# Attention loops of a graph network: order of VectorE's work, and how GpSimd fetches its row numbers

### Which function is being tuned?

```python
def gatv2_layer(x, Wl, bl, Wr, br, att, bias, src, dst, n):
    xl = (x @ Wl + bl).reshape(n, H, C)
    xr = (x @ Wr + br).reshape(n, H, C)
    e = jax.nn.leaky_relu(xl[src] + xr[dst], NEG_SLOPE)
    logits = jnp.einsum('ehc,hc->eh', e, att)
    m = jax.ops.segment_max(logits, dst, num_segments=n)
    ...
    p = jnp.exp(logits - jax.lax.stop_gradient(m)[dst])
    denom = jax.ops.segment_sum(p, dst, num_segments=n)
    alpha = p / (denom[dst] + 1e-16)
    out = jax.ops.segment_sum(xl[src] * alpha[:, :, None], dst, num_segments=n)
    return out.mean(axis=1) + bias
```

### Which lines change?

On VectorE, a step's rows' product now stands ahead of the addition of the sums of two steps before. In the bodies that do both logits and sums, the number of the block for the next addition is loaded between `weighted` and `over_channels` of the step before; the first steps of a body load it just before the addition. On GpSimd, the copy of six numbers for three steps is gone: each gather is followed by the copy of the one column that the same gather of the next step needs. A gather waits for its numbers and for its free slot, no longer for `oht_done` or `r_done`.

```diff
@@ -58,6 +58,7 @@
 ZS = SELF + NS
 QS = NS // J + SELF
 AGGS = NS + GROUPS + 1
+NUMBERS = 2 * NS + 2
 AHEAD = 8
 WIDE = 8 + 8 * 5
 
@@ -467,6 +468,10 @@
 
                 pool.sem_inc(passed, 1)
 
+            def number(k, s, t):
+
+                nc.gpsimd.tensor_copy(idx[:, s, t:t + 1], srci[:, bass.ds(k, 1), t]).then_inc(idx_done, 1)
+
             pool.sem_inc(idx_done, AHEAD)
             pool.sem_inc(xp_done, AHEAD)
             pool.wait_ge(s_seq, 96)
@@ -475,28 +480,24 @@
                 pool.wait_ge(x_new, l + 1)
                 then()
                 nc.gpsimd.memset(acc[:], 0.0).then_inc(acc_done, 1)
+                for t in range(2):
+                    number(0, 0, t)
                 pool.wait_ge(tab_new, 16 * (l + 1))
                 then()
                 with pool.Fori(0, GROUPS) as g:
                     with pool.Fori(0, BODIES // 2) as i:
                         k0 = (g * BODIES + i * 2) * S6
-                        for a in range(0, 2 * S6, 3):
-
-                            nc.gpsimd.tensor_copy(idx[:, a:a + 3, :], srci[:, bass.ds(k0 + a, 3), :]).then_inc(idx_done, 1)
-                            pool.wait_ge(idx_done, AHEAD + ((l * GROUPS + g) * BODIES + i * 2) * 2 + a // 3 + 1)
-                            for s in range(a, a + 3):
-
-                                pool.wait_ge(front_done, AHEAD + l * ZS + k0 + s + 1 - S6)
-                                pool.wait_ge(xs_done, AHEAD + l * NS + k0 + s + 1 - S6)
-                                for t in range(2):
-                                    if t == 0:
-                                        pool.wait_ge(oht_done, AHEAD + l * NS + k0 + s + 1 - 3)
-                                    else:
-                                        pool.wait_ge(r_done, AHEAD + l * ZS + k0 + s + 1 - 8)
-                                    then()
-                                    nc.gpsimd.indirect_dma_start(
-                                        out=xg[:, s % S6, t, 96:128], out_offset=None, in_=table,
-                                        in_offset=bass.IndirectOffsetOnAxis(ap=idx[:, s, t:t + 1], axis=0)).then_inc(gat[s % S6], 16)
+                        for s in range(2 * S6):
+
+                            pool.wait_ge(front_done, AHEAD + l * ZS + k0 + s + 1 - S6)
+                            pool.wait_ge(xs_done, AHEAD + l * NS + k0 + s + 1 - S6)
+                            for t in range(2):
+                                pool.wait_ge(idx_done, AHEAD + l * NUMBERS + (k0 + s) * 2 + t + 1)
+                                then()
+                                nc.gpsimd.indirect_dma_start(
+                                    out=xg[:, s % S6, t, 96:128], out_offset=None, in_=table,
+                                    in_offset=bass.IndirectOffsetOnAxis(ap=idx[:, s, t:t + 1], axis=0)).then_inc(gat[s % S6], 16)
+                                number(k0 + s + 1, (s + 1) % (2 * S6), t)
 
                 pool.wait_ge(f_g, l + 1)
                 then()
@@ -524,7 +525,7 @@
 
                 pool.wait_ge(pa_done, HELD + k + 3 - S6)
                 nc.gpsimd.tensor_copy(idx[:, 3 * half:3 * half + 3, :], srci[:, bass.ds(k, 3), :]).then_inc(idx_done, 1)
-                pool.wait_ge(idx_done, AHEAD + LAYERS * GROUPS * BODIES * 2 + k // 3 + 1)
+                pool.wait_ge(idx_done, AHEAD + LAYERS * NUMBERS + k // 3 + 1)
 
             pool.wait_ge(tab_new, 16 * (LAYERS + 1))
             pool.wait_ge(l1_go, 1)
@@ -1143,8 +1144,11 @@
                     pg[:, 2 * j:2 * j + 2, bass.ds(c, 1), :].rearrange("p e o h -> p e (o h)").unsqueeze(3).to_broadcast([P, 2, H, C1]),
                     ALU.mult).then_inc(px_done, 1)
 
-            def add_sums(l, g, k, r):
-                b = v.value_load(brow[0:1, bass.ds(k, 1)], min_val=0, max_val=BLOCKS - 1)
+            def block_at(k):
+                return v.value_load(brow[0:1, bass.ds(k, 1)], min_val=0, max_val=BLOCKS - 1)
+
+            def add_sums(l, g, k, r, b):
+
                 v.wait_ge(agg_done, AHEAD + l * NS + k + 1)
                 v.wait_ge(acc_done, AHEAD + l * AGGS + 2 + g + k)
                 sums = acc[:, bass.ds(b, 1), :].rearrange("p o a -> p (o a)")
@@ -1154,10 +1158,13 @@
                 k0 = (g * BODIES + i) * S6
                 for s in range(S6):
                     r = s % 2
-                    if b and (s > 1 or not starts_group):
-                        add_sums(l, g - 1, k0 - GS + s - 2, r)
+                    adds = b and (s > 1 or not starts_group)
                     if b:
                         weigh_rows(l, g - 1, i, k0 - GS + s, s)
+                    if adds and not a:
+                        add_sums(l, g - 1, k0 - GS + s - 2, r, block_at(k0 - GS + s - 2))
+                    if adds and a:
+                        add_sums(l, g - 1, k0 - GS + s - 2, r, block_at(k0 - GS + s - 2) if s == 0 or (starts_group and s == 2) else ahead)
                     if a and s == J:
                         chunk_logits(l, g, i, 0)
                     if a and s == 0 and not starts_group:
@@ -1166,6 +1173,9 @@
                         one_hot_t(l, g, i, k0 + s + 5, s + 5)
                     if a:
                         weighted(l, k0 + s, r)
+                    if b and a and s + 1 < S6 and (s > 1 or not starts_group):
+                        ahead = block_at(k0 - GS + s - 1)
+                    if a:
                         over_channels(l, k0 + s, r, (g * BODIES + i) * 2 + s // J, s // J, s % J)
 
             def dve_group(l, g, a, b):
@@ -1176,8 +1186,8 @@
                 if a:
                     chunk_logits(l, g, BODIES - 1, 1)
                 if b:
-                    add_sums(l, g - 1, g * GS - 2, 0)
-                    add_sums(l, g - 1, g * GS - 1, 1)
+                    add_sums(l, g - 1, g * GS - 2, 0, block_at(g * GS - 2))
+                    add_sums(l, g - 1, g * GS - 1, 1, block_at(g * GS - 1))
 
             def early_places(l, g, steps):
                 for s in steps:
```

### What does the profiler show before the change?

How to read it: one execution, slowest core, us unless ns; L and a number is a source line. 1 busy time by engine, 2 the same in 40 slices (tenths; PEclk the granted TensorE clock), 3 DMA queues, 4 the chain that set the end, 5 groups by cost and what they waited for, 6 DMA issues and landing times. The chain is left out here.

```text
span 8893.4 us, 171925 instructions
## 1 busy us (share of the span) xinstructions
PE 6469.4 (73%) x27124; PEld 4778.3 (54%) x27125; DVE 6631.4 (75%) x13114; ACT 3690.4 (41%) x12703; POOL 4039.2 (45%) x4588
## 2 busy tenths in 40 slices
PE   0777777776467777777646777777764688888887
PEld 0455545554445554555444555455544577777776
DVE  7577777777357777777735777777773899999998
ACT  0244444444124544444512444444451344444443
POOL 1555545550165554555116555455511445445454
PEclk7799989999579999999957999989995555555555
DMA  2111111110011111111001111111100111111112
GB/s 92 31 29 28 32 26 28 29 28 7 6 30 29 29 31 27 28 29 28 7 6 30 29 28 31 27 29 28 29 7 11 31 28 29 28 28 29 28 29 26
DMA packets 219584, 242.26 MB, mean 27 GB/s; under 512 B 74765, under 2 KB 200718, under 8 KB 219022
## 3 DMA queue, kind: packets, MB, share of 16 engines
q1 hardware_dynamic: 95630, 166.58, 6.1%
q0 software_dynamic: 123776, 74.17, 5.8%
HBM read 227.26 MB, written 13.20 MB: 27 GB/s over the span
## 5 line engine op out<-in xcount | busy, mean ns | idle before, releaser
L497 POOL DMA_INDIRECT xg<-table,idx x2880 | 2830.7, 983 | 2496.9 <-issue 1396.1
L604 PE MATMUL psum<-px,oh 128*128 128x272 f32 x5760 | 1748.0, 428 | 838.1 <-issue 341.4
L589 PE MATMUL psum<-wz,xt 128*128 x6072 | 1959.5, 417 | 180.5 <-ACT lin L800 77.0
L604 PEld LDWEIGHTS psum<-px,oh 128*128 128x128 f32 x5760 | 1010.1, 195 | 1312.0 <-issue 1020.9
L589 PEld LDWEIGHTS psum<-wz,xt 128*128 128x128 f32 x6072 | 1010.0, 202 | 683.0 <-issue 314.4
L731 PE MATMUL psum<-w2e,xt 65*128 65x256 f32 x1920 | 1083.4, 668 | 315.4 <-issue 121.1
L1140 DVE TENSOR_TENSOR px<-xs,pg 128x528 f32 (+1 forms) x1440 | 1032.4, 717 | 202.7 <-issue 167.2
L780 ACT ACTIVATE dist<-iota_f,ndloc 128x128 f32<-128x128 f32 x2880 | 998.7, 394 | 442.1 <-PE psum L604 189.7
L1151 DVE TENSOR_TENSOR acc<-acc,psum 128x272 f32 x1440 | 629.8, 437 | 682.1 <-issue 559.6
L1121 DVE TENSOR_REDUCE lr<-u 128x16 f32<-128x512 f32 x1518 | 1037.3, 685 | 124.6 <-DVE u L1113 82.6
L1113 DVE SCALAR_TENSOR_TENSOR u<-psum,atts 128x512 f32<-128x512 f32 x1518 | 1038.9, 684 | 95.8 <-PE psum L591 64.8
(11 more groups left out here) (270 smaller groups left out, 7710.2 us busy)
## 6 DMA issues: line engine op xcount, KB each, us to landing
dr<-dlocs SPq DMA_DIRECT2D x480, 192.0 KB
xg<-table,idx POOLq DMA_INDIRECT x3840
at<-w_rows SPq DMA_DIRECT2D x160, 192.0 KB
fl<-flags SPq DMA_DIRECT2D x30, 576.2 KB
flags<-fl SPq DMA_DIRECT2D x10, 576.2 KB, 3.2
table<-xn SPq DMA_DIRECT2D x3, 784.0 KB, 3.6
xp<-keys SPq DMA_DIRECT2D x5, 385.0 KB, 4.3
u<-keys SPq DMA_DIRECT2D x5, 385.0 KB, 4.5
```

The costliest lines, as they stand in the source:

```text
L497: nc.gpsimd.indirect_dma_start(out=xg[:, s % S6, t, 96:128], out_offset=None, in_=table, in_offset=bass.IndirectOffsetOnAxis(ap=idx[:, s, ...
L589: pe.matmul(out_z, xt[:, r, e * P:(e + 1) * P], wz[:, bass.ds(l, 1), :].rearrange("p o z -> p (o z)"), start=True, stop=False)
L604: last = pe.matmul(agg_ps(r), oh[:, r, e, :], px[:, r, e, :], start=(e == 0), stop=(e == 1))
```

### What were the times without the change?

| | before |
|---|---|
| time, median of 3 runs | 8910.49 us (8901.90 to 8915.74) |
| profiled execution, its own time | 8895.32 us |
| its span in the trace | 8893.4 us |
| TensorE matmul busy | 6469.4 us, 73% |
| VectorE busy | 6631.4 us, 75% |
| ScalarE busy | 3690.4 us, 41% |
| GpSimd busy | 4039.2 us, 45% |
| granted TensorE clock, mean | 0.782 of full speed |

### Did it help?

The kernel now needs 0.76% more time.

| | before | after |
|---|---|---|
| time, median of 10 runs each | 8903.09 us (8894.19 to 8917.96) | 8970.98 us (8951.00 to 8994.57) |
| ratio to before, 95% interval | | 1.0076 (1.0063 to 1.0089) |
| span of the profiled execution | 8893.4 us | 8962.4 us |
| VectorE busy | 6631.4 us | 6556.0 us |
| GpSimd busy | 4039.2 us | 4673.8 us |

The kernel is 0.8% slower. The gaps that the change went for did shrink. These are the two VectorE groups and GpSimd's two in the page after: count, then busy time and mean of one, then the idle time of the engine just before them.

What follows compares the result with a forecast made beforehand. VectorE and TensorE were taken to set the attention loops' pace together. From 8903.09 us before, 0.30 us a step, 390 us, was to come off, with nothing for earlier gathers: 8520 us, range 8340 to 8740.

Steps and rivals of the forecast that it cites:

- VectorE's gaps: Attention steps: idle 0.38 us before the block sum and 0.16 us before the rows' product; at most 700 us removable.
- the 3.1 us that TensorE was thought to hold them to: Attention steps: TensorE, its next-step gates coming after the weighted product, has little room below 3.1 us.
- 0.30 us a step, 390 us: Attention steps: expected gain out of 0.54 us, as part of the load may show and loop heads keep gaps.
- found room: GpSimd in the attention steps: its work costs 2.9 us a step, under the new 3.2 us.
- gathers by free slots start earlier: GpSimd's gathers in the attention steps: an earlier start gains nothing, since TensorE rarely waits for them.
- The rival: GpSimd's copies in attention: 0.65 us each if most meet VectorE, step 3.78 us, about 9300 us; slower end 0.09.

Runs made afterwards that it cites:

- VectorE's part alone: Kernel before with only VectorE's new order, product first and the load moved, GpSimd's section as before: 8822.02 us, ratio 0.9915.
- GpSimd's part alone: Kernel before with only the change's GpSimd section, column copies and gathers by free slots, VectorE in its old order: 8896.91 us, ratio 0.9995.

### Why was the prediction wrong?

**The outcome and its cause.** Forecast were 8520 us; measured were 8970.98 us, a ratio of 1.0076. The kernel is slower because its gathers lost their two waits for VectorE: with only these put back into the changed kernel it took 8788.93 us, 0.9870 of before, and in the 1269 steps counted in each trace (those whose products run beside logits) the stops of ScalarE of over 4 us fell from 110 to 46. In the stop looked at here ScalarE, TensorE and VectorE stood still together while GpSimd gathered on. By the two ratios (1.0076 / 0.9870 = 1.0209) the free-slot rule costs about 2.1% (1.9% where the copies for three steps are kept, 1.0101 / 0.9915), more than the rest of the change brings.

**VectorE's gaps: the mechanism was right.** The forecast was that the product and the moved load hide 0.38 and 0.16 us of idle time in a step, 700 us at most. Without gathers the old order took 8585.02 us and the new one 7935.26: 650 us, or 0.50 us in each of 1296 steps. The median step fell to 2.48 us and the mean to 2.80, below the 3.1 us that TensorE was thought to hold them to. That 0.30 of the 0.54 us would be won was thus too cautious where no gathers run.

**The step that failed first: that 0.30 us a step, 390 us, would stay.** With the gathers in place, VectorE's part alone brought 77 us (8898.70 to 8822.02 us). The sum counted gaps on one engine and took the rest of the step as given. In place of the gaps came steps in which ScalarE, TensorE and VectorE stop together: 341 of 1269 took over 4 us, for 78 in the kernel before. That the gathers bring them is shown: without gathers 24 were left, and none over 5 us.

The traces also show where a stop begins. With VectorE's part alone, 305 of 1056 recorded semaphore updates of TensorE's sums came over 1 us after their matmul's modelled end; in the whole change it was 443 of 969, in the kernel before 53 of 834, and without gathers none of 1242 (new order) or 1269 (old). VectorE's register instructions took over 0.6 us 532, 410 and 71 times in the same three kernels, and never over 0.34 us without gathers. So beside the gathers the signal of a finished matmul often comes late, and VectorE's register instructions run slow; by which path a gather does this no run tells.

The forecast had compared GpSimd's work with the length of a step, found room, and not asked what a gather does to the others while it runs. The trace before had a hint: from 1615.06 to 1622.35 us six gathers ran with pauses of 0.30 us, and there two steps took 4.3 and 5.2 us instead of 3.2, with VectorE idle ahead of instruction after instruction:

```profile
1620.82 0.71 DVE L1140 TENSOR_TENSOR px<-xs,pg 128x528 f32 x1 [1.00 <-issue]
1622.20 0.29 DVE L1108 TENSOR_SCALAR oht<-dr,iota_p 128x256 bf16<-128x256 bf16 x1 [0.67 <-issue]
1623.63 0.69 DVE L1113 SCALAR_TENSOR_TENSOR u<-psum,atts 128x512 f32<-128x512 f32 x1 [1.14 <-issue]
```

**The step that decided the sign: "gathers by free slots start earlier, but TensorE rarely waits for them, so I give that nothing".** This is right beside the old order, where GpSimd's part alone took 8896.91 us (0.9995), and wrong beside the new one. The old waits tied each gather to a one-hot or a reduction of VectorE; with them put back, GpSimd waited only 89.8 us in all for ScalarE's copy of rows, which frees a slot. By free slots it waited 1201.5 us for that copy. With the slots freed one step later this wait was 1583.7 us, the time 1.0188 of before, and the stops of ScalarE over 4 us 147. That they rise together in these runs is an observation; that the one makes the other was not isolated, and beside VectorE's old order free slots brought 769.2 us of this wait at no cost in time.

**The rival was the wrong one.** The way to a slower end that the forecast named held that 24 copies in twelve steps for 4 would make GpSimd the slowest engine, with 0.65 us for a copy that meets VectorE. A copy took 229 ns on average, and the changed kernel with the old waits, with all these copies, was faster than VectorE's part alone with copies for three steps (0.9870 and 0.9915; their intervals just part).

**The clock.** TensorE ran 247 us at half clock within the counted steps before and 956 us after. The records hold two levels only, 0.50 and 1.00 of full speed, that is 1.2 and 2.4 GHz, and in the stop looked at here the fall, at 1613.1 us, came while TensorE stood idle for 3.89 us; the clock rose again at 1619.9, with TensorE at work for 5.27 of the 6.8 us before. The Trainium skill, page "TensorE: Matmul & The Clock Gate", Part 1, says that the clock is gated by how busy the array has been, and that activity releases it; the trace agrees in the order of events. Page rows of the granted clock in 40 slices, first before, then after:

```profile
PEclk7799989999579999999957999989995555555555
```

```profile
PEclk7788888889568888888956888888895555555555
```

The whole attention part is lower, not one place. How much of the 2.1% is due to the stops and how much to the slower clock behind them wasn't separated.

**What stays open.** What in a gather delays TensorE's semaphores and VectorE's register instructions wasn't tried: GpSimd's own work on it, its packets or its semaphores. The recording itself may have a part, as with gathers it holds only some of the updates (969 of 1262 for the sums after); no run tells. Nor is it settled why a gather that follows ScalarE's copy does more harm than one that follows VectorE.

### What carries over to other kernels?

A wait that looks idle may be keeping two streams apart. Before it is taken out, ask what the engine behind it will then run beside, and time the change once with that wait alone put back: here that single edit turned 0.8% slower into 1.3% faster.

A gap that is closed on the busiest engine is worth its length only if the others go on. Count the long steps as well as the median step: here the median went from 3.28 to 3.12 us while the mean rose from 3.43 to 3.47.

To see whether a side engine disturbs the main loop, take its work out for one run under the old order and one under the new: 650 us against 77 us told where the gain had gone.

### What did the runs show of the hardware?

Indirect DMAs from GpSimd slowed steps in which TensorE waited for no rows, though the DMA engines were busy for only about 0.13 of the time in the stretch looked at: without them the mean step was 3.32 us for 3.43 in the old order and 2.80 for 3.34 in the new (the traces without gathers are of another chip, on which the kernel before took 8987.62 us and not 8903.09). In their presence ScalarE stood still for 5.28 us at once; without them its longest idle time in these steps was 1.9 us.

Beside the gathers semaphore updates of TensorE came late, 443 of 969 by over 1 us for the sums of the changed kernel; without them every recorded one came within 0.02 us of the modelled end. A load of a register from SBUF took 0.30 us (median of 1242), and at most 0.33 without gathers.

Without the gathers TensorE, VectorE and ScalarE held a median step of 2.48 us in the new order, and the time at half clock in the counted steps was 176 us, less than the 247 us of the kernel before.
